# Running three quarters of a token tile's query/key matmuls in one step

### Which function is being tuned?

```python
xn = layernorm(x)
bm = mask.reshape(128, 32, 128, 32).sum(axis=(1, 3)) > 0        # blocks of 32 x 32
attn = xn @ (weight * spread(bm)).T + bias
q, k = xn @ Wq.T, xn @ Wk.T                                     # 8 heads of 32
w = softmax((q * k).sum(over 32) / sqrt(32), over the 8 heads)
h = xn @ A.T                                                    # 8 heads of 16
ffn = xn @ W.T + b + (w * h) @ Bm
out = x + attn + ffn
```

### What does the change do?

In each step TensorE ran quarter 1 of the tile one step back, quarter 2 of the tile two back, and quarter 3 of the tile three back. Now it runs quarters 1, 2 and 3 of the tile one step back. The loop still has 20 steps, and `gen_h`, `join_stats` and quarter 0 keep their places.

```diff
             for step in range(NT + 4):
                 for part in (1, 2, 3):
-                    if 0 <= step - part < NT:
-                        gen(step - part, part)
+                    if 1 <= step <= NT:
+                        gen(step - 1, part)
                 if step == NT:
                     t.wait_ge(S["c_ld"], 32)
                     t.wait_ge(S["v_rs"], NT)
```

### What does the profiler show before the change?

How to read it: one execution, slowest core, us unless ns; L and a number is a source line. 1 busy time by engine, 2 the same in 40 slices (tenths; PEclk the granted TensorE clock), 3 DMA queues, 4 the chain that set the end, 5 groups by cost and what they waited for, 6 DMA issues and landing times.

```text
span 1183.1 us, 14908 instructions; the slowest of 8 cores (1172.4 to 1183.3 us)
## 1 busy us (share of the span) xinstructions
PE 1082.0 (91%) x4920; PEld 485.2 (41%) x4920; DVE 677.8 (57%) x767; ACT 126.8 (11%) x215; POOL 247.9 (21%) x230
## 2 busy tenths in 40 slices
PE   0469986996689999999999999999999999999998
PEld 0124432442334444444444444444444444444443
DVE  2447874565557646764766477556665665665001
ACT  3467764100000000000000000000000000000000
POOL 3112221001201222112312222121113121212122
PEclk9879997997889999999999999999999999999999
DMA  7999963798788998999799989989998899887223
GB/s 194 228 293 293 277 216 126 223 256 274 243 290 290 323 291 265 313 332 308 240 329 321 289 272 333 331 248 289 331 312 269 291 321 310 272 296 264 72 72 107
DMA packets 106268, 313.60 MB, mean 265 GB/s; under 512 B 12112, under 2 KB 13264, under 8 KB 106192
## 3 DMA queue, kind: packets, MB, share of 16 engines
q1 hardware_dynamic: 64800, 234.98, 61.6%
q10 hardware_dynamic: 37008, 67.19, 16.3%
q0 software_dynamic: 4384, 10.49, 5.7%
HBM read 285.34 MB, written 33.55 MB: 270 GB/s over the span
## 4 chain that ended last, share of the span: by engine, by line
PE 79%; DMA 11%; DVE 3%; issue 2%; ACT 2%; POOL 1%; SPq 1%; POOLq 0%; DVEq 0%; ACTq 0%
PE PS L628 70%; PE PS L582 4%; DMA XN<-xs 3%; DMA STG<-xs 2%; DMA STG<-mask 2%; PE PS L638 2%; DMA STG<-wf 2%; PE PS L598 1%; ACT WH L335 1%; DMA R<-xr 1%; DVE MS L456 1%; SPq L239 1%; ACT WH L339 1%; DMA out<-R 1%; DVE WR L488 1%
## 5 line engine op out<-in xcount | busy, mean ns | idle before, releaser
L628 PE MATMUL PS<-WR,XN 128*128 128x512 bf16 x4096 | 912.0, 380 | 13.9 <-DVE WR L488 11.4
L628 PEld LDWEIGHTS PS<-WR,XN 128*128 128x128 bf16 x4096 | 401.1, 98 | 501.6 <-issue 24.3
L318 POOL TENSOR_TENSOR R<-R 128x512 f32<-128x512 f32 x128 | 184.0, 1438 | 686.8 <-DMA R<-xr 686.8
L495 DVE TENSOR_TENSOR R<-PS,R 128x512 f32<-128x512 f32 x128 | 88.2, 689 | 290.3 <-PE PS L638 199.2
L488 DVE TENSOR_TENSOR WR<-STG 128x1024 bf16<-128x1024 f32 x128 | 173.1, 1352 | 77.1 <-DMA STG<-wf 62.2
L475 DVE TENSOR_TENSOR STG<-STG,BME 128x1024 f32<-128x1024 f32 x128 | 168.9, 1319 | 19.2 <-DMA STG<-wa 17.2
L456 DVE TENSOR_REDUCE MS<-STG 128x16 bf16<-128x1024 int32 x128 | 149.8, 1211 | 20.6 <-DMA STG<-mask 20.3
L582 PE MATMUL PS<-WR,XN 128*128 128x512 bf16 x512 | 128.6, 414 | 4.3 <-DMA WR<-wqk 4.3
L582 PEld LDWEIGHTS PS<-WR,XN 128*128 128x128 bf16 x512 | 53.6, 107 | 72.8 <-issue 24.5
L569 PE MATMUL PS<-SMALL,qm_sb 128*128 128x8 f32 x32 | 7.2, 298 | 64.2 <-ACT WH L339 39.0
L638 PE MATMUL PS<-R,WH 128*128 128x512 bf16 x128 | 48.8, 381 | 0.0
(11 more groups left out here) (45 smaller groups left out, 202.3 us busy)
## 6 DMA issues: line engine op xcount, KB each, us to landing
STG<-mask SPq DMA_DIRECT2D x128, 512.0 KB, 7.7
STG<-wa SPq DMA_DIRECT2D x128, 512.0 KB, 7.4
STG<-wf SPq DMA_DIRECT2D x128, 512.0 KB, 6.2
R<-xr ACTq DMA_DIRECT2D x128, 256.0 KB, 7.3
out<-R ACTq DMA_DIRECT2D x128, 256.0 KB, 6.4
XN<-xs SPq DMA_DIRECT2D x36, 512.0 KB, 10.1
STG<-xs SPq DMA_DIRECT2D x28, 512.0 KB, 8.8
WR<-wqk POOLq DMA_DIRECT2D x8, 512.0 KB, 25.3
```

The source lines that it names most:

```text
L318: g.tensor_tensor(xres(j), xres(j), bias_c(c), op=ALU.add)\
L495: v.tensor_tensor(xres(j), bank(j % 7), xres(j), op=ALU.add)\
L628: return t.matmul(bank(j % 7), xn[:, ti, u % NJ, two, :], wc[:, u % RING, two, :], start=(u % NJ == 0 and two == 0), stop=False)
```

### How long did it take before?

| | |
|---|---|
| time, median of 3 runs | 1185.33 us (1182.86 to 1187.06) |
| the profiled execution's own time | 1185.36 us |
| its span on the slowest core (core 4) | 1183.1 us; cores 1172.4 to 1183.3 us |
| TensorE busy (matmul) | 1082.0 us, 91%, 4920 instructions |
| VectorE, GpSimd, ScalarE busy | 677.8, 247.9, 126.8 us |
| DMA | 313.60 MB, mean 265 GB/s |
| query/key matmuls (L582) | 512, 128.6 us busy, 379 ns in the median |
| statistics matmuls (L569) | 32 instructions, 64.2 us idle before them |

### Did it help?

The edit cost 0.87% of the run time.

| | before | after |
|---|---|---|
| time, median | 1186.19 us (4 runs: three from 1182.86 to 1187.06, the fourth 1297.08) | 1195.49 us (1193.55 to 1197.11, 4 runs) |
| ratio | | 1.0087, 95% interval 1.0057 to 1.0117 |
| the profiled execution's own time | 1185.36 us | 1194.92 us |
| its span by core | 1172.4 to 1183.3 us, mean 1178.3 | 1173.6 to 1193.0 us, mean 1183.7 |

The change was measured twice more beside the experiments: ratio 0.9993 (0.9923 to 1.0063) and 1.0012 (0.9989 to 1.0035). The 95% intervals of these differences come from drawing whole executions again at random.

What follows compares the result with a forecast made beforehand. The prediction took the first 230 us as bound by in-order TensorE's statistics matmuls, which gate normalising and now wait for weight loads. A net 4.7 us of delay on 1185 us, with little gain at the end, gave 1190 us (1184.5 to 1195).

Steps and rivals of the forecast that it cites:

- The matmuls only move, and steps 3 to 16 hold the same work: First 230 us, TensorE: 24 matmuls, about 5.2 us, move from the last steps into steps 1 and 2; steps 3-16 keep 24.
- The last of the eight loads lands at about 60 us, and tile 2's statistics matmul moves from 46.55 to about 62: Step 1: TensorE needs all eight query/key weight loads first; the slowest takes 39.3 us, so the matmul moves to about 62 us.
- Part of that hides in ScalarE's waits for data, the next two statistics matmuls come at 72 and 83 us, and about 5 us remain, 4.7 as the net: Tiles 3 and 4: ScalarE's waits of 6.69 and 2.30 us absorb part; matmuls then follow after about 10.4 us; net 4.7 us.
- Nothing behind gives it back: Rest of the first phase: a loop of loads, statistics and matmuls has nothing to return the remaining about 5 us.
- The earlier end of the query/key matmuls brings little: End of first phase: VectorE still waits for the block sum, then weight loads to 241 us; TensorE's earlier finish becomes waiting.
- The rival: the moved work pays back at the start through a better clock, and the time stays: Fill at the start: TensorE's moved work pays back at a better clock; time stays at 1185 us; chance of same 0.32.
- So the time is 1190 us, and at most 1195: Whole kernel: net 4.7 us slower gives 1190 us, between 1184.5 and 1195; chance of slower 0.58.

### Why was the prediction right about the cause and wrong about the time?

The main cause: TensorE, which runs in order, now waits in one step for all eight query/key weight loads before it comes to the statistics matmul of tile 2 (L569, the tiny matmul that joins a token tile's statistics; the tile is normalised, and its staging slots are loaded anew, only behind it). With that one wait put alone into the kernel before, and no matmul moved, cores at full clock (granted clock 0.9625 or more) ended 3.4 us later on the mean, 1181.3 against 1177.9 us; with the change it was 1181.3 us too. A still longer wait in the same place, to 68.8 us, ended 9.3 us later; with the order of before for the first tiles, and the query/key matmuls of the last tiles alone run early, cores ended 2.2 us earlier.

The steps of the prediction, one by one:

- *The matmuls only move, and steps 3 to 16 hold the same work.* Right. From tile 4 to tile 11 the delay of the statistics matmuls stays at 3.2 to 3.4 us in two traces of the change; in the third it goes from 3.9 to 4.6.
- *The last of the eight loads lands at about 60 us, and tile 2's statistics matmul moves from 46.55 to about 62.* Right: 62.7 us on the mean of the cores.
- *Part of that hides in ScalarE's waits for data, the next two statistics matmuls come at 72 and 83 us, and about 5 us remain, 4.7 as the net.* Right in kind, too large in size. The first came at 72.2, the second at 81.6. With data present one statistics matmul followed the other after 9.4 to 9.6 us, not 10.4; in the kernel before, too, the tiles from 5 to 8 had followed each other after 9.3 to 9.7 us. Tile 4's comes 19.0 us after tile 2's whenever the delay binds: 62.7 and 81.6 with the change, 61.8 and 80.8 with the one wait, 68.8 and 87.8 with the longer wait. Before, it came at 78.2, so tile 2's may slip to about 59.2 us (78.2 - 19.0) for nothing. Of the 15.7 us that the change delays it, some 12.3 are hidden and 3.4 remain.
- *Nothing behind gives it back.* Right. The later loads are issued when slots come free, so they start later too: from 72 to 84 us the DMA engines were 99% busy before, 59% with the change and 5% with the longer wait. The longer wait was 9.5 us late at tile 4 and 9.3 us late on the mean end.
- *The earlier end of the query/key matmuls brings little.* Right in direction: TensorE then waits 3.83 us for the scores, and VectorE soon for weight loads. In all three traces of the change the mean delay falls by 1.1 to 1.2 us at the fifth of VectorE's mixing steps (L488), and 0.7 to 1.0 us of that is back two steps later, behind the weight loads. Changed alone, the end of the phase made the cores 2.2 us faster on the mean.
- *The rival: the moved work pays back at the start through a better clock, and the time stays.* The clock did rise, on core 6 from a granted 0.80 to 0.86 between 60 and 90 us. But TensorE was idle 1.44 and 2.10 us in front of the statistics matmuls of tiles 3 and 4 even so, until ScalarE was done; faster matmuls brought nothing there.
- *So the time is 1190 us, and at most 1195.* This is the step that failed: 1195.49 us. Its sum has one term, the net delay of 4.7 us, read from one core, and takes it as the shift of the slowest of eight; for what the slowest core does beyond the others it has nothing. Only 3.4 of the 10.2 us between 1185.33 and 1195.49 belong to the delay. In the profiled executions the mean over the cores ended 5.4 us later, and the slowest core 9.3 us above the mean, where before it was 5.0.

That excess of the slowest core isn't shown to belong to the change. On the chip with the most executions with all cores at full clock, the slowest core ended 7.3 us above the mean before (13 executions) and 6.9 us with the change (nine). And in the first measurement the two executions with all cores at full clock took 1193.55 and 1194.92 us, inside the range; in the other two, 1196.05 and 1197.11 us, a pair of cores had a granted clock of 0.947 to 0.959. The range was missed by half a microsecond, and scatter of this kind is enough for that; what holds in the later measurements is the delay, and it is smaller than forecast.

The parts don't add up to better than 2 us: a delay of 3.4 us at the start and a gain of 2.2 at the end would leave 1.2, and the cores at full clock measured 3.4 and 2.4 (2.2 to 4.4 and 1.1 to 3.8). Where the difference comes from stays open.

What made the mean of the first trace 2 us later than the delay is only partly known. In the second phase (the multiplication by the mixed weights) TensorE also waited for VectorE's evacuations of results (L495); the waits on core 6, from 285 to 540 us, were (line and tile, what it waited for, us in total, times, longest)

```profile
PE PS L610 <- DVE MS L456: 14.4, 1, 14.4
PE PS L628 <- DVE R L495: 4.9, 3, 2.4
PE PS L628 <- DVE WR L488: 2.4, 1, 2.4
```

and before, on the same core,

```profile
PE PS L610 <- DVE MS L456: 14.7, 1, 14.7
```

Behind 300 us the waits for evacuations came to 2.7 us on the mean of the eight cores, against 1.5 before, while the mean delay grew from 3.7 us at 300 us to 5.4 at the end. In the second and third traces of the change they came to 1.9 and 2.1 us, and the delay was 2.3 and 2.3, 3.5 and 3.2: nothing was added. The two later measurements gave the ratios 0.9993 (0.9923 to 1.0063) and 1.0012 (0.9989 to 1.0035) where the first gave 1.0087. So a loss beyond 3 us isn't shown to belong to the change; whether a later start raises the chance of such waits in the second phase stays open.

One point more, on the loads. The weight loads are all issued on GpSimd's queue by 21.6 us and land one by one over the next 40 us, because they share the DMA engines with the tile loads; from 30 to 64 us of the change the two queues moved (packets, MB, share of 16 engines)

```profile
q0 software_dynamic: 1115, 4.05, 69.5%
q1 hardware_dynamic: 1109, 3.42, 31.8%
```

The Trainium skill, "DMA: Bandwidth & Descriptors", section "SWDGE vs HWDGE vs iDMA", says that loads issued from GpSimd and from the hardware queues feed different internal queues of each DMA engine, which serves them in turn. The trace agrees: 1115 packets against 1109, and within 3 of each other in every 5 us from 30 to 60 us.

### What carries over to other kernels?

Before regrouping work on an engine that runs in order, list every wait that the moved work brings along and what stands behind it: here the 24 moved matmuls cost nothing that the runs could tell, but the waits for their weights came in front of a tiny matmul on which the freeing of staging slots hangs. Price a delay as what is left after the idle time in front of the next links of the loop, and look at whether the DMA engines run dry behind it. On eight cores, read the cause from the mean over cores of the same landmark, and give the time of the slowest core its own scatter; four executions of a kernel weren't enough to tell 3 us from 10.

### What was not expected of the hardware?

TensorE's granted clock drops by pairs of cores (0 and 1, 2 and 3, and so on): in 53 executions of the kernel before beside the experiments both cores of a pair had a granted clock below 0.9625 in 66 cases (a whole die counts as two), and one core alone in none. There 92 core spans at a granted clock of 0.945 to 0.96 averaged 1195 us, and 292 at 0.9625 or more 1179 us. That is more than the change is worth, and it fell on every one of the four pairs.

Such a mean hides when the clock was low. In three traces one pair was low (with the end of the phase changed alone, with its start changed alone, with the one wait alone); both of its cores had a granted clock of 0.81 from 80 to 200 us, where the cores of before and after had 0.93 to 0.97, and 1.00 again from 400 us on. They came to the block sum 8 to 14 us behind the mean of the other cores of their execution. So the loss falls mostly in the first phase, the one that the change works on.

Eight loads issued within 4 us landed one every 4.2 to 4.9 us up to 40 us after their issue, while the two queues moved equal numbers of packets (1115 and 1109 from 30 to 64 us): a load's place in its queue says little of its landing while another queue is full.
